# Two of twelve value blocks of a masked attention split into high and low fp32r parts

## The edit

Of the 12 value blocks of a chunk, the last two are computed as three fp32r products of high and low parts where they were one f32 product. ScalarE copies the high part of a chunk's last 64 columns of each quadrant into `probs_hi`, VectorE subtracts it in place to leave the low part in `cols_of`; the values are split likewise, once. ScalarE copies one quadrant of a chunk in place of two, DMAs seven in place of six. To make room, `query_lo` lies over `xt_sb`, the result over `x_sb`, the weights over a part of `cols_of`, and `summed_t` has one buffer; the loads of `xt_sb` and `x_sb` wait accordingly.

```diff
--- before.py
+++ after.py
+    SPLIT = 2
+    PLAIN = BLOCKS - SPLIT
...
-        return (5, 2, 2) if k in HELPED else (8, 2, 0)
+        return (5, 2, 2) if k in HELPED else (8, 1, 0)
...
+        def twice(name, shape):
+            at = nc.sbuf_base
+            plain = sb(name, shape, F32)
+            return plain, nc.alloc_sbuf_tensor_at(f"{name}_r", shape, F32R, offset=at)
...
-        values_sb = sb("values_sb", [P, CHUNKS, BLOCKS, P], F32)
+        values_sb, values_lo = twice("values", [P, CHUNKS, BLOCKS, P])
+        values_hi = sb("values_hi", [P, CHUNKS, SPLIT, P], F32R)
+        probs_hi = sb("probs_hi", [P, 8, SPLIT * Q], F32R)
-        cols_of = sb("cols_of", [P, TURNED, 2, 4, PART], F32)
+        cols_of, cols_lo = twice("cols_of", [P, TURNED, 2, 4, PART])
-        query_lo = sb("query_lo", [P, 2, 2 * P], F32R)
-        xt_sb = sb("xt_sb", [P, 2, 2 * P], F32)
+        xt_sb, query_lo = twice("query_lo", [P, 2, 2 * P])
-        out_sb = sb("out_sb", [P, 2, 2, P], F32)
-        summed_t = sb("summed_t", [P, 2, 2 * P], F32)
+        summed_t = sb("summed_t", [P, 2 * P], F32)
...
+        def split_columns(cols, k):
+            return cols[:, k % TURNED, :, :, PLAIN * Q :].rearrange("p t a m -> p (t a) m")
...
@@ pe, sum_values @@
-                    probs = cols_of[:, k % TURNED, :, :, b * Q : (b + 1) * Q].rearrange("p t a m -> p (t a) m")
-                    last = pe.matmul(sum_ps[p % 2][:, 0, :], values_sb[:, k % CHUNKS, b, :], probs,
-                                     start=q == 0 and b == 0, stop=q == STEPS - 1 and b == BLOCKS - 1)
+                    to = sum_ps[p % 2][:, 0, :]
+                    first, end = q == 0 and b == 0, q == STEPS - 1 and b == BLOCKS - 1
+                    if b < PLAIN:
+                        probs = cols_of[:, k % TURNED, :, :, b * Q : (b + 1) * Q].rearrange("p t a m -> p (t a) m")
+                        last = pe.matmul(to, values_sb[:, k % CHUNKS, b, :], probs, start=first, stop=end)
+                        continue
+                    if b == PLAIN:
+                        pe.wait_ge(probs_ready, k + 1)
+                        if k < CHUNKS:
+                            pe.wait_ge(values_ready, k + 1)
+                    n = b - PLAIN
+                    v_hi = values_hi[:, k % CHUNKS, n, :]
+                    v_lo = values_lo[:, k % CHUNKS, b, :]
+                    p_hi = probs_hi[:, :, n * Q : (n + 1) * Q]
+                    p_lo = split_columns(cols_lo, k)[:, :, n * Q : (n + 1) * Q]
+                    pe.matmul(to, v_hi, p_hi, start=first, stop=False)
+                    pe.matmul(to, v_hi, p_lo, start=False, stop=False)
+                    last = pe.matmul(to, v_lo, p_hi, start=False, stop=end)
...
@@ act @@
+            def values_high(i):
+                act.wait_ge(values_landed[i], 16 * 4)
+                nc.scalar.activation(values_hi[:, i, :, :], values_sb[:, i, PLAIN:, :],
+                                     ACT.Copy).then_inc(values_hi_ready, 1)
+            def probs_high(k):
+                if by_dma(k):
+                    act.wait_ge(moved[k % TURNED], moves_landed(k))
+                act.wait_ge(pool_moved, k + 1)
+                act.wait_ge(act_moved, k + 1)
+                if k in HELPED:
+                    act.wait_ge(dve_moved, HELPED.index(k) + 1)
+                if k:
+                    act.wait_ge(steps_summed, CHUNK_STEPS * k)
+                nc.scalar.activation(probs_hi[:, :, :], split_columns(cols_of, k), ACT.Copy).then_inc(probs_hi_ready, 1)
...
                 exp(g)
+                if g % 2 and g >= 5:
+                    if g // 2 - 2 < CHUNKS:
+                        values_high(g // 2 - 2)
+                    probs_high(g // 2 - 2)
                 if g + UNITS < ALL_UNITS:
                     mask(g + UNITS)
                 if g % 2 == 0 and g:
                     move(g // 2 - 1)
             move(ALL_CHUNKS - 1)
+            for k in (ALL_CHUNKS - 2, ALL_CHUNKS - 1):
+                probs_high(k)
...
@@ dve @@
+            def values_low(i):
+                dve.wait_ge(values_hi_ready, i + 1)
+                nc.vector.tensor_tensor(values_lo[:, i, PLAIN:, :], values_sb[:, i, PLAIN:, :],
+                                        values_hi[:, i, :, :].bitcast(F32), ALU.subtract).then_inc(values_ready, 1)
+            def probs_low(k):
+                dve.wait_ge(probs_hi_ready, k + 1)
+                nc.vector.tensor_tensor(split_columns(cols_lo, k), split_columns(cols_of, k),
+                                        probs_hi[:, :, :].bitcast(F32), ALU.subtract).then_inc(probs_ready, 1)
...
+                if g % 2 == 0 and g >= 4:
+                    if g // 2 - 2 < CHUNKS:
+                        values_low(g // 2 - 2)
+                    probs_low(g // 2 - 2)
                 if p >= 0 and u == 0:
                     invert_denom(p)
...
+            probs_low(ALL_CHUNKS - 2)
             norm(PAIRS - 2)
+            probs_low(ALL_CHUNKS - 1)
```

More of the change, by code:

```diff
@@ L94, in gnn_attention_norm @@
         keys_lo = sb("keys_lo", [P, cols], F32R)
-        values_sb = sb("values_sb", [P, CHUNKS, BLOCKS, P], F32)
+        values_sb, values_lo = twice("values", [P, CHUNKS, BLOCKS, P])
+        values_hi = sb("values_hi", [P, CHUNKS, SPLIT, P], F32R)
+        probs_hi = sb("probs_hi", [P, 8, SPLIT * Q], F32R)
         ring = sb("ring", [P, SLOTS, 2, CHUNK], I32)
-        cols_of = sb("cols_of", [P, TURNED, 2, 4, PART], F32)
+        cols_of, cols_lo = twice("cols_of", [P, TURNED, 2, 4, PART])
         query_hi = sb("query_hi", [P, 2, 2 * P], F32R)
-        query_lo = sb("query_lo", [P, 2, 2 * P], F32R)
-        weight_sb = sb("weight_sb", [P, P], F32)
+        xt_sb, query_lo = twice("query_lo", [P, 2, 2 * P])
         identity = sb("identity", [P, P], F32)
-        xt_sb = sb("xt_sb", [P, 2, 2 * P], F32)
         x_sb = sb("x_sb", [P, 2, 2, P], F32)
-        out_sb = sb("out_sb", [P, 2, 2, P], F32)
-        summed_t = sb("summed_t", [P, 2, 2 * P], F32)
+        summed_t = sb("summed_t", [P, 2 * P], F32)
         unit_max = sb("unit_max", [P, 3, 2, CHUNKS], F32)
@@ L121, in gnn_attention_norm @@
         sum_ps = [psum(f"sum_ps{i}", [P, 2, 2 * P]) for i in range(2)]
+        weight_sb = cols_of[:, TURNED - 1, 0, 0, :P]
         inputs = ring[:, SLOTS - 2 :, :, :].bitcast(F32).rearrange("p s a n -> p (s a n)")
@@ L154, in gnn_attention_norm @@
         turned_back = sem("turned_back")
+        values_hi_ready = sem("values_hi_ready")
+        values_ready = sem("values_ready")
+        probs_hi_ready = sem("probs_hi_ready")
+        probs_ready = sem("probs_ready")
         denom_ready = sem("denom_ready")
@@ L189, in load_xt @@
             def load_xt(p):
-                sp.dma_start(xt_sb[:, p % 2, :],
-                             x_t[:, p * 2 * P : (p + 1) * 2 * P]).then_inc(xt_landed[p % 2], 16)
+                if p >= 2:
+                    sp.wait_ge(scores_made, UNITS * (p - 1))
+                sp.dma_start(xt_sb[:, p % 2, :], x_t[:, p * 2 * P : (p + 1) * 2 * P]).then_inc(xt_landed[p % 2], 16)
             def load_x(p):
+                if p >= 2:
+                    sp.wait_ge(out_stored[p % 2], 16 * (p // 2))
                 sp.dma_start(x_sb[:, p % 2, :, :], rows_of(x, p)).then_inc(x_landed[p % 2], 16)
@@ L219, in store @@
                 sp.wait_ge(normed, p + 1)
-                sp.dma_start(rows_of(out, p), out_sb[:, p % 2, :, :]).then_inc(out_stored[p % 2], 16)
-            sp.dma_start(weight_sb[:, :], weight_t).then_inc(weight_landed, 16)
+                sp.dma_start(rows_of(out, p), x_sb[:, p % 2, :, :]).then_inc(out_stored[p % 2], 16)
+            sp.dma_start(weight_sb, weight_t).then_inc(weight_landed, 16)
             for h in range(GROUPS):
@@ L242, in _ @@
             load_x(1)
-            sp.wait_ge(query_ready, 1)
-            load_xt(2)
             for k in range(ALL_CHUNKS):
@@ L251, in _ @@
                     store(p - 2)
+                if c == 0 and p + 2 < PAIRS:
+                    load_xt(p + 2)
                 if c == 1 and p >= 2:
-                    sp.wait_ge(y_ready, p - 1)
                     load_x(p)
-                if c == CHUNKS - 1 and p + 3 < PAIRS:
-                    sp.wait_ge(query_ready, p + 2)
-                    load_xt(p + 3)
             store(PAIRS - 2)
@@ L271, in make_keys @@
                     pe.wait_ge(keys_ready, h - 1)
-                pe.matmul(sum_ps[h % 2][:, :, :].rearrange("p a n -> p (a n)"), weight_sb[:, :],
+                pe.matmul(sum_ps[h % 2][:, :, :].rearrange("p a n -> p (a n)"), weight_sb,
                           inputs[:, h * GROUP : (h + 1) * GROUP],
@@ L319, in turn_back @@
                     last = pe.transpose(sum_ps[p % 2][:, 1, t * P : (t + 1) * P],
-                                        summed_t[:, p % 2, t * P : (t + 1) * P], identity[:, :])
+                                        summed_t[:, t * P : (t + 1) * P], identity[:, :])
                 last.then_inc(turned_back, 1)
```

(21 more changed lines are left out.)

## The program it belongs to

```python
def _L0_gnn_ref(xx_anchor, input, adj, weight):
    anchor_adj = jnp.einsum('md,de,ne->mn', xx_anchor, weight, input)
    scores = jnp.where(adj > 0, anchor_adj, NEG_PAD)
    atten = jax.nn.softmax(scores / TEMPERATURE, axis=1)
    return atten @ input
x = _layernorm(x + _L0_gnn_ref(x, L0_gnn_input, adj, L0_gnn_weight), axis=-1)
```

## The kernel as it stood

| | |
|---|---|
| time, median of 3 | 947.23 us (946.72 to 948.08) |
| profiled execution: time, span | 947.93 us, 946.1 us |
| granted TensorE clock, mean | 0.994 |
| TensorE busy with matmuls | 920.8 us, 97% |
| VectorE busy | 749.1 us, 79% |
| ScalarE busy | 751.1 us, 79% |
| GpSimd busy | 683.4 us, 72% |
| main DMA queue, share of 16 engines | 72.4% |

### Profiler output for the unedited kernel

How to read it: one execution, slowest core, us unless ns; L and a number is a source line. 1 busy time by engine, 2 the same in 40 slices (tenths; PEclk the granted TensorE clock), 3 DMA queues, 4 the chain that set the end, 5 groups by cost and what they waited for, 6 DMA issues and landing times.

```text
span 946.1 us, 12484 instructions
## 1 busy us (share of the span) xinstructions
PE 920.8 (97%) x4104; PEld 772.4 (82%) x4104; DVE 749.1 (79%) x914; ACT 751.1 (79%) x784; POOL 683.4 (72%) x875
## 2 busy tenths in 40 slices
PE   6879999999999999999999999999999999999987
PEld 3658888888888888888888888888888888888876
DVE  3897788878878878788788778887887788878885
ACT  4688797797977977978879779789797797797972
POOL 0477867876878778768777786787687867876774
PEclk9989999999999999999999999999999999999999
DMA  8978777877777768767786777686877776877732
GB/s 334 337 199 252 250 240 214 271 232 237 240 249 256 227 208 279 244 223 251 237 260 219 237 253 260 210 270 218 264 222 243 251 246 214 272 226 239 220 95 61
DMA packets 91905, 223.86 MB, mean 237 GB/s; under 512 B 13633, under 2 KB 65729, under 8 KB 91841
## 3 DMA queue, kind: packets, MB, share of 16 engines
q1 hardware_dynamic: 90816, 219.93, 72.4%
q0 software_dynamic: 1024, 3.15, 1.4%
HBM read 163.64 MB, written 3.15 MB: 176 GB/s over the span
## 4 chain that ended last, share of the span: by engine, by line
PE 94%; DVE 2%; DMA 2%; SPq 1%; issue 1%; ACT 0%; POOLq 0%; DVEq 0%; POOL 0%
PE sum_ps L312 51%; PE score_ps L292 14%; PE score_ps L290 14%; PE score_ps L291 14%; DMA ring<-inputs_t_dram 2%; DVE ring L404 1%; PE sum_ps L319 1%; PE sum_ps L272 1%; DVE ring L419 1%; SPq L216 0%; ACT ring L364 0%; DVE cols_of L426 0%; DMA cols_of<-ring 0%; SPq L225 0%; ACT cols_of L373 0%
## 5 line engine op out<-in xcount | busy, mean ns | idle before, releaser
L540 POOL COPY cols_of<-ring 32x768 f32<-32x768 f32 x755 | 624.2, 827 | 212.1 <-DVE ring L419 181.0
L312 PE MATMUL sum_ps<-cols_of,values_sb 128*128 128x256 f32 x2304 | 586.3, 379 | 2.6 <-DMA cols_of<-ring 2.6
L312 PEld LDWEIGHTS sum_ps<-cols_of,values_sb 128*128 128x128 f32 x2304 | 435.7, 189 | 82.8 <-issue 2.9
L364 ACT ACTIVATE ring<-ring,exp_bias 128x1536 f32<-128x1536 f32 x192 | 301.7, 1572 | 144.5 <-DVE exp_bias L414 142.2
L419 DVE STREAM_TRANSPOSE ring<-ring 128x1536 f32<-128x1536 f32 x192 | 339.6, 1769 | 83.2 <-ACT ring L364 83.1
L404 DVE CUSTOM_DVE_ANT_0 ring<-score_ps,ring 128x1536 f32<-128x1536 f32 x192 | 333.2, 1735 | 39.4 <-PE score_ps L292 36.4
L290 PE MATMUL score_ps<-keys_hi,query_hi 128*128 128x512 f32 x576 | 328.8, 571 | 9.5 <-DVE unit_max L404 9.5
L357 ACT ACTIVATE ring<-ring 128x1536 f32<-128x1536 int32 x192 | 282.5, 1472 | 11.9 <-DMA ring<-adj_dram 11.9
L292 PE MATMUL score_ps<-keys_hi,query_lo 128*128 128x512 f32 x576 | 227.9, 396 | 0.0
L291 PE MATMUL score_ps<-keys_lo,query_hi 128*128 128x512 f32 x576 | 226.2, 393 | 0.0
L373 ACT ACTIVATE cols_of<-ring 32x768 f32<-32x768 f32 x195 | 164.3, 842 | 8.1 <-DVE ring L419 4.8
(11 more groups left out here) (24 smaller groups left out, 135.4 us busy)
## 6 DMA issues: line engine op xcount, KB each, us to landing
ring<-adj_dram SPq DMA_DIRECT2D x178, 768.0 KB, 5.8
cols_of<-ring SPq DMA_DIRECT2D x572, 96.0 KB, 2.2
ring<-adj_dram SPq DMA_DIRECT2D x7, 1536.0 KB, 19.0
xt_sb<-x_t_dram SPq DMA_DIRECT2D x24, 128.0 KB, 5.8
values_sb<-values_dram POOLq DMA_DIRECT2D x16, 192.0 KB, 14.7
x_sb<-x_dram SPq DMA_DIRECT2D x24, 128.0 KB, 5.9
out_dram<-out_sb SPq DMA_DIRECT2D x24, 128.0 KB, 6.1
ring<-inputs_t_dram SPq DMA_DIRECT2D x3, 768.0 KB, 15.7
```

What stands on the lines that cost most here:

```text
L312: last = pe.matmul(sum_ps[p % 2][:, 0, :], values_sb[:, k % CHUNKS, b, :], probs, start=q == 0 and b == 0, stop=q == STEPS - 1 and b == BL ...
L364: nc.scalar.activation(unit(g), unit(g), ACT.Exp, bias=exp_bias[:, p % 3, t : t + 1], scale=SCALE, accum_out=unit_sum[:, p % 3, t, c : c + ...
L540: last = nc.gpsimd.tensor_copy(turned(k, a, c), quadrant(k, a, c))
```

## On the chip

The kernel now needs 0.94% more time.

The changed kernel takes 956.01 us (median of 4 runs, 955.76 to 957.61) against 947.4 us for the kernel before in the same rounds: a ratio of 1.0094, with a 95% interval of 1.0082 to 1.0106. It is slower. Its profiled execution has a span of 954.4 us, at a mean granted TensorE clock of 0.989.

What follows compares the result with a forecast made beforehand. The prediction took TensorE to bound the kernel (94% of the span); 21 us saved there, less some 4 us lost as VectorE becomes nearly as tight, gave 930 us, range 922 to 946.

Steps and rivals of the forecast that it cites:

- TensorE's saving: TensorE's split value blocks: 0.11 us a product, 0.33 us a block, so 0.11 us saved a block, 21 us in all.
- the feared way to 971 us: Split blocks on TensorE: weight loads of 0.19 us don't hide, a block takes 0.57 us, 24 us added; slower 0.13.
- The failed step: VectorE's 96 new subtractions, 690 ns each, take at most 66 us and fit into its waits for TensorE.
- 4 us of loss: Allowance of some 4 us for VectorE becoming nearly as tight as TensorE, with bunched waits at the pair boundaries.
- The room: VectorE's waits for TensorE, 55.3 + 39.4 us, less 21 us; 66 us of subtractions leave only about 8 us.
- The latency argument: High part on ScalarE, then low part on VectorE: the chain has five steps, 7.8 us, until TensorE's block ten.

## Looking back

### Why the prediction was wrong

**TensorE's saving: right in kind, too large by half.** The prediction took 0.11 us for an fp32r product of 256 columns, worked out from transposes and from products of 512 columns, and 21 us in all. Measured are 0.12 us from one product to the next, 0.23 us at the first of each row of six, 0.15 us saved a chunk, and 14.1 us in all: with VectorE's subtraction left out the kernel took 933.5 us against 947.7 before. The weight loads, shown with 0.19 us each, did hide; the feared way to 971 us, with 0.19 us a product, did not happen. The Trainium skill, page "TensorE: Matmul & The Clock Gate", section "Back-to-back issue gap", gives 262 cycles at 2.4 GHz as the gap of an isolated product of 256 columns, without saying for which type; from this 262 / 2.4 GHz = 0.109 us is an estimate. The trace, with its 0.12 us at a granted clock of 1.00, is close to it and a little above.

**The failed step: what the subtraction takes of VectorE.** The prediction charged at most 66 us (96 x 690 ns) of work to VectorE, put the subtraction's wait for its input at nothing, found that the work fitted into VectorE's waits for TensorE, and allowed 4 us of loss. The subtraction took 124.6 us of VectorE's time: 90.5 us busy at 942 ns each, and 34.1 us of standing in the program until ScalarE had made the high part. The room was not the error: the prediction counted 55.3 + 39.4 - 21, about 74 us (3 of the 39.4 us were waits for ScalarE), while with nothing subtracted VectorE waits 97.6 us for TensorE, and its waits for ScalarE's exponentials are down from 83.1 to 46.0 us. But 124.6 us don't fit into 97.6 either. TensorE comes to wait for masked units, a pair of row tiles takes 37.76 us in mid-run (the mean of the first 21 of 23 intervals from one pair's transposes to the next) where without the subtraction it takes 37.00, and the 14.1 us won are lost together with 8 to 9 us more.

**The main cause is the subtraction's work and wait together, 124.6 us on VectorE; the wait is the part that the prediction left out.** With only ScalarE's copy of the high part moved ahead of the exponential before it, the wait fell from 34.1 to 1.1 us and the kernel took 938.05 us, 18 us less than the changed kernel and faster than before by 0.98%, with all subtractions in place at 86.0 us. So work well above the predicted 66 us still leaves a gain, and it is the wait on top of it that turned the gain into a loss. The wait without most of the work does little harm either: with the subtraction cut to an eighth and 28.1 us of wait left, the kernel took 935.6 us. Taking away most of the work or nearly all of the wait brings back 20 or 18 us of the 22.5 us lost against the run without the subtraction, so the loss can't be shared out between the two. Five runs line up by what the subtraction takes of VectorE, busy and waiting; the last column is the mean time of a pair of row tiles in mid-run:

| run | VectorE's time for it, us | kernel, us | a pair, us |
|---|---|---|---|
| subtraction left out | 0 | 933.5 | 37.00 |
| cut to 64 of 512 elements | 68.2 | 935.6 | 37.00 |
| high part copied earlier | 87.1 | 938.05 | 37.00 |
| the change as it is | 124.6 | 956.0 | 37.76 |
| ScalarE with two quadrants, DMAs six | 150.7 | 961.0 | 37.95 |

Up to 87.1 us the mid-run keeps TensorE's pace of 37.00 us, from 124.6 us on it does not; where in between it tips no run shows. The 97.6 us of room are a guide and no exact bound: VectorE still waited 44.5 us for TensorE in the run with 87.1 us, and 20.6 us in the changed kernel. What the first three kernels differ by lies at the ends of the program: of the 4.5 us between the first and the third, 4.2 us lie in the last two intervals, where TensorE waits 3.6 us for the last subtractions. A sixth run is off the line in its time only: with the subtraction one unit later in VectorE's program it took 72.6 us and the kernel 945.6 us. In mid-run that kernel keeps TensorE's pace too, 37.00 us a pair, so its 12 us are lost at the ends, 10.6 us of them in the last two intervals, where TensorE waits 9.3 us for the last subtractions. The rest of the loss at the ends was not traced.

**The latency argument looked at the wrong engine.** The prediction said that the chain of high part and low part has 7.8 us until TensorE needs it. That was right: TensorE waited only 5.8 us in the whole run for low parts, all of it after 880 us. But VectorE waits for the high part too, in the middle of its own fixed order, and holds up masks and transposes that TensorE needs next.

**The seventh DMA quadrant did not make the loss.** It lengthened the adjacency's waits (ScalarE's masks waited 73.3 us where they had waited 11.9), but putting it back on ScalarE brought these waits to 15.0 us and made the kernel 961.0 us, and with the subtraction cut to an eighth the masks waited 65.4 us in a kernel of 935.6 us. Whether six DMA quadrants would do better with the high part copied early was not tried.

### What to carry to other kernels

Charge a new operation on a nearly full engine with its busy time and with the time it will stand in that engine's program for its input; on an engine that has little room left, a wait counts as work does. When an operation has two stages on two engines, ask of both engines when their input comes, not only of the last consumer. Before dropping a change that ends slightly slower, look for a wait between two engines that comes from the order of their programs: here a swap of two statements turned a loss of 0.94% into a gain of 0.98%. And read the pace of mid-run apart from the ends of the program: here one variant lost all of its 12 us at the ends.

### What the runs showed of the hardware that was not expected

The same subtraction of 512 elements took between 0.69 and 1.36 us in the changed kernel. What GpSimd was doing goes with it in two places. Timelines of VectorE and of GpSimd, changed kernel (start us, us):

```profile
488.17 0.69 DVE L489 TENSOR_TENSOR cols_of_r<-cols_of,probs_hi 128x512 fp32r<-128x512 f32 x1 [0.64 <-ACT probs_hi L421]
...
515.85 1.32 DVE L489 TENSOR_TENSOR cols_of_r<-cols_of,probs_hi 128x512 fp32r<-128x512 f32 x1
```

```profile
488.30 0.62 POOL L613 TENSOR_TENSOR var_eps<-mean_var,eps 128x2 f32<-128x2 f32 x1
...
509.76 6.87 POOL L606 COPY cols_of<-ring 32x768 f32<-32x768 f32 x8 [0.20 <-DVE ring L472]
```

The one at 488.17 began while GpSimd was idle and took 0.69 us; GpSimd's tiny addition at 488.30, whose mean was 0.19 us in the kernel before, took 0.62 us and ended only after it. The one at 515.85 began during eight copies of about 0.86 us each and took 1.32 us. So whichever starts second seems to wait for the other. That the two meet the Trainium skill says on the page "SBUF — State Buffer", section "Who interferes with whom": "A DVE instruction with two SBUF inputs contends with a GpSimd instruction that reads SBUF". These rows agree. The 690 ns of the prediction came from a subtraction with one input in PSUM, which the first 512-column groups of this kernel use. With the subtraction right behind a transpose it was the copies that became longer, by 25.2 us in sum against the changed kernel, and the subtraction was back at 696 ns. How much of the kernel's time hangs on this contention by itself was not tried; with it in place but without the wait the kernel took 938.05 us.
